# Two-layer relational graph convolution: a new order of layer 1's items, places fetched for 16 steps at once, and a ring of 24 one-hot rows

### What is the reference?

```python
def _rgcn_layer(x, src, dst, edge_type, w_rel, root, bias):
    seg = dst * NUM_REL + edge_type
    sums = segment_sum(x[src], seg, num_segments=N * NUM_REL)
    cnt = segment_sum(ones(seg.shape), seg, num_segments=N * NUM_REL)
    mean = (sums / maximum(cnt, 1.0)[:, None]).reshape(N, NUM_REL, -1)
    return einsum('nrd,rdo->no', mean, w_rel) + x @ root + bias

edge_type = argmax(edge_attr_42[:, 16:-16], axis=1)
h0 = maximum(layernorm(x), 0)
h = relu(_rgcn_layer(h0, src, dst, edge_type, w_rel1, root1, b1))
out = x + _rgcn_layer(h, src, dst, edge_type, w_rel2, root2, b2)
```

### What was edited?

In layer 1 each group of slots is followed by one group of nodes (before, by two and one in turn), so that 20 groups of nodes and the one after the last group of slots come at the end. TensorE's queue fetches the places of 16 steps, 32 values, in one fetch at the step where they begin; before, it fetched 8 values for a quad, in the middle of the quad before. The ring of one-hot rows has 24 rows; its second half shares memory with `dT`, so VectorE waits for the last product of the layer before it first writes there. The two bounds that VectorE waits on every third quad are packed in one word for two units, loaded once in two units.

```diff
+LOAD = 16
+LOADS = -(-STEPS // LOAD)
-O_RING = 12
+O_RING = 24
+O_OWN = 12
...
         order.append((True, e))
-        for _ in range(0 if e == EG - 1 else 2 - e % 2):
-            order.append((False, nodes[d]))
-            d += 1
+        order.append((False, nodes[d]))
+        d += 1
...
-        dT = sb("dT", [P, 2, GROUP])
+        one_hot = sb("one_hot", [P, O_OWN + 2 * K, P])
+        dT = one_hot[:, O_OWN:, :].rearrange("p (a k) n -> p a (k n)", a=2)
-        one_hot = sb("one_hot", [P, O_RING, P])
...
-            def one_hots(layer, q):
+            def one_hots(layer, q, word):
                 if q % 3 == 0:
                     u = q // 3 if layer == 0 else UNITS - 1 - q // 3
-                    need, clear = ((need_up, clear_up), (need_down, clear_down))[layer]
-                    groups = dve.value_load(need[0:1, u:u + 1], min_val=1, max_val=AG)
-                    fours = dve.value_load(clear[0:1, u:u + 1], min_val=1, max_val=BANKS)
-                    dve.wait_ge(S["ready"][layer], groups)
+                    if word is None or u % 2 == layer:
+                        word = dve.value_load(hold[0:1, layer, u // 2:u // 2 + 1], min_val=0, max_val=(1 << 31) - 1)
+                    held = word >> (16 * (u % 2))
+                    dve.wait_ge(S["ready"][layer], held & 255)
                     alone(dve, S["dve_ticks"])
-                    dve.wait_ge(S["clear"][layer], fours)
+                    dve.wait_ge(S["clear"][layer], (held >> 8) & 255)
                     alone(dve, S["dve_ticks"])
-                wait(dve, S["added"][layer], q - 2)
+                if q == O_OWN // 4:
+                    for h in range(2):
+                        dve.wait_ge(S[("M", "M2")[layer]][h], len((ITEMS1, ITEMS2)[layer]))
+                wait(dve, S["added"][layer], q - O_RING // 4 + 1)
...
-            def places_of(layer, q):
-                sq = q if layer == 0 else QUADS - 1 - q
+            def places_of(u):
                 _, at = nc.values_load_multi_w_load_instructions(
-                    step_at[0:1, 4 * sq:4 * sq + 4, :].rearrange("p s v -> p (s v)"), engines=[mybir.EngineType.PE],
-                    min_val=0, max_val=(4 * RING - 1) * C, skip_runtime_bounds_check_because="places modulo 32")
+                    step_at[0:1, LOAD * u:LOAD * u + LOAD, :].rearrange("p s v -> p (s v)"),
+                    engines=[mybir.EngineType.PE], min_val=0, max_val=(4 * RING - 1) * C,
+                    skip_runtime_bounds_check_because="places modulo 32")
                 return at
 
             def adds(layer):
-                after = places_of(layer, 0)
+                u = None
                 for q in range(QUADS):
-                    at = after
-                    pe.wait_ge(S["hot"][layer], q + 1)
                     for n, (k, b, step) in enumerate(quad_steps(layer, q)):
-                        v = 2 * (step % 4)
+                        if step // LOAD != u:
+                            u = step // LOAD
+                            at = places_of(u)
+                        if n == 0:
+                            pe.wait_ge(S["hot"][layer], q + 1)
+                        v = 2 * (step % LOAD)
                         ins = T.matmul(sums[:, bass.ds(at[v + 1], C)], one_hot[:, b, :], eg_flat[:, bass.ds(at[v], C)],
                                        start=False, stop=False, skip_group_check=True)
-                        if n == 1 and q + 1 < QUADS:
-                            after = places_of(layer, q + 1)
                     ins.then_inc(S["added"][layer], 1)
```

More of the change, by code:

```diff
@@ L230, in build @@
         exists, power, two = carve(LAST), carve(LAST), carve(2)
+        need_up, need_down, clear_up, clear_down = (carve(UNITS, I32) for _ in range(4))
+        unit_two = carve(2 * (UNITS + 1), I32).rearrange("p (w u) -> p w u", w=2)
         again = Arena(cand_words)
@@ L245, in build @@
         starts = sb("starts", [1, 2], I32)
-        step_at = sb("step_at", [1, STEPS, 2], I16)
-        clear_up, clear_down = sb("clear_up", [1, UNITS], I32), sb("clear_down", [1, UNITS], I32)
+        step_at = sb("step_at", [1, LOADS * LOAD, 2], I16)
+        hold = sb("hold", [1, 2, (UNITS + 1) // 2], I32)
         done_at = sb("done_at", [1, 2, (BANKS + 1) // 3], I32)
-        need_up, need_down = sb("need_up", [1, UNITS], I32), sb("need_down", [1, UNITS], I32)
         free_up, free_down = sb("free_up", [1, AG - 1], I32), sb("free_down", [1, AG - 1], I32)
@@ L907, in step_places @@
                 own.done(V.tensor_copy(row_c[o], row_b[o]))
-                V.tensor_scalar(step_at[:, :, 0], row_c[o], float(C), None, ALU.mult)
+                V.memset(step_at[:, STEPS:, :], 0)
+                V.tensor_scalar(step_at[:, 0:STEPS, 0], row_c[o], float(C), None, ALU.mult)
                 own.done(V.tensor_copy(row_b[o], b_of[o]))
@@ L911, in step_places @@
                 own.done(V.tensor_copy(row_c[o], row_b[o]))
[L912 to L923, removed]
@@ L924, in step_places @@
-                V.tensor_scalar(clear_up[:, :], clear_up[:, :], 1.0, None, ALU.add)
-                own.done(V.tensor_scalar(clear_down[:, :], clear_down[:, :], -1.0, float(BANKS), ALU.mult, ALU.add))
+                V.tensor_scalar(step_at[:, 0:STEPS, 1], row_c[o], float(C), None, ALU.mult)
+                V.tensor_copy(need_up[o], units(row_a)[:, :, 11])
+                V.tensor_copy(need_down[o], units(row_a)[:, :, 0])
+                V.tensor_copy(clear_up[o], units(b_of)[:, :, 11])
+                own.done(V.tensor_copy(clear_down[o], units(b_of)[:, :, 0]))
@@ new lines, in step_places @@
+                V.tensor_scalar(need_up[o], need_up[o], 3, None, ALU.logical_shift_right)
+                V.tensor_scalar(need_down[o], need_down[o], 3, None, ALU.logical_shift_right)
+                V.tensor_scalar(clear_up[o], clear_up[o], 2, None, ALU.logical_shift_right)
+                own.done(V.tensor_scalar(clear_down[o], clear_down[o], 2, None, ALU.logical_shift_right))
+                V.tensor_scalar(need_up[o], need_up[o], 1.0, None, ALU.add)
+                V.tensor_scalar(need_down[o], need_down[o], -1.0, float(AG), ALU.mult, ALU.add)
@@ new lines, in step_places @@
+                V.tensor_scalar(clear_up[o], clear_up[o], 256.0, 256.0, ALU.mult, ALU.add)
+                V.tensor_scalar(clear_down[o], clear_down[o], -256.0, 256.0 * BANKS, ALU.mult, ALU.add)
+                own.done(V.memset(unit_two[o], 0))
+                V.tensor_tensor(unit_two[o, 0, 0:UNITS], need_up[o], clear_up[o], ALU.add)
+                own.done(V.tensor_tensor(unit_two[o, 1, 0:UNITS], need_down[o], clear_down[o], ALU.add))
+                pairs = unit_two[o].rearrange("p w (u n) -> p w u n", n=2)
@@ L927, in step_places @@
+                own.done(V.tensor_scalar(hold[:, :, :], pairs[:, :, :, 1], 16, None, ALU.logical_shift_left))
+                own.done(V.tensor_tensor(hold[:, :, :], hold[:, :, :], pairs[:, :, :, 0], ALU.bitwise_or))
                 dve.wait_ge(S["ends_T"], 1)
@@ L1002, in one_hots, with all_one_hots @@
                 ins.then_inc(S["hot"][layer], 1)
-            for q in range(QUADS):
-                one_hots(0, q)
+                return word
+            def all_one_hots(layer):
+                word = None
+                for q in range(QUADS):
+                    word = one_hots(layer, q, word)
+            all_one_hots(0)
             def residual(n):
@@ L1038, in _ @@
             dve.wait_ge(S["added"][0], QUADS)
-            for q in range(QUADS):
-                one_hots(1, q)
+            all_one_hots(1)
         @block.scalar
```

### What did one profiled run look like?

How to read it: one execution, slowest core, us unless ns; L and a number is a source line. 1 busy time by engine, 2 the same in 40 slices (tenths; PEclk the granted TensorE clock), 3 DMA queues, 4 the chain that set the end, 5 groups by cost and what they waited for, 6 DMA issues and landing times.

```text
span 1659.6 us, 25553 instructions
## 1 busy us (share of the span) xinstructions
PE 1167.2 (70%) x6406; PEld 1015.1 (61%) x6406; DVE 894.0 (54%) x3216; ACT 709.7 (43%) x1773; POOL 824.0 (50%) x810
## 2 busy tenths in 40 slices
PE   0595777777796666676667788887766666666666
PEld 0364666777775655566556788777745555555555
DVE  6998999777744333433433565554423333333332
ACT  0595867999983222222222333332312222222221
POOL 0305887777155444353530777777447344443420
PEclk9997978999996555555665899988975555555565
DMA  7002666765433444332321666799825555333322
GB/s 190 20 1 77 181 180 199 243 196 172 136 108 118 153 153 153 117 99 92 98 87 73 190 204 202 219 311 303 277 86 163 149 143 149 103 97 92 90 76 76
DMA packets 211312, 239.58 MB, mean 144 GB/s; under 512 B 19120, under 2 KB 173162, under 8 KB 210922
## 3 DMA queue, kind: packets, MB, share of 16 engines
q1 hardware_dynamic: 185832, 185.99, 35.2%
q0 software_dynamic: 25344, 51.96, 12.5%
HBM read 139.20 MB, written 98.68 MB: 143 GB/s over the span
## 4 chain that ended last, share of the span: by engine, by line
PE 37%; issue 19%; POOL 8%; DMA 5%; DVE 0%; SPq 0%; ACT 0%; ACTq 0%; DVEq 0%; POOLq 0%
PE sums L1317 34%; POOL eg L567 8%; DMA xr<-pre 4%; PE sums L1197 2%; PE sums L1183 1%; DVE outr L1030 0%; DMA eg<-pre,src_pre 0%; DMA slots<-outr 0%; DMA pre<-acc 0%; SPq L370 0%; SPq L484 0%; DVE one_hot L1000 0%; ACT dT L1151 0%; ACT acc L1131 0%; DVE outr L1028 0%
## 5 line engine op out<-in xcount | busy, mean ns | idle before, releaser
L1317 PE MATMUL sums<-eg,one_hot 128*128 x2344 | 565.6, 417 | 279.0 <-issue 266.8
L1317 PEld LDWEIGHTS sums<-eg,one_hot 128*128 128x128 f32 x2344 | 487.5, 308 | 358.3 <-issue 358.3
L1000 DVE TENSOR_SCALAR one_hot<-n_no,near,inv 128x128 f32<-128x128 f32 x1172 | 328.5, 354 | 529.5 <-PE sums L1317 490.4
L567 POOL DMA_INDIRECT eg<-slots,place x392 | 373.2, 952 | 479.9 <-PE sums L1317 286.2
L1197 PE MATMUL sums<-w_all,dT 128*128 128x128 f32 (+1 forms) x2400 | 368.0, 307 | 87.6 <-ACT outr L1079 39.2
L1197 PEld LDWEIGHTS sums<-w_all,dT 128*128 128x128 f32 x2400 | 331.7, 205 | 120.1 <-issue 105.3
L1131 ACT ACTIVATE acc<-sums 128x512 f32<-128x512 f32 x196 | 117.0, 597 | 592.3 <-PE sums L1317 592.3
L567 POOL DMA_INDIRECT eg<-in_x,src_all x200 | 223.0, 1115 | 134.7 <-DVE src_all L743 70.6
L567 POOL DMA_INDIRECT eg<-pre,src_pre x200 | 208.6, 1043 | 115.4 <-issue 60.1
L1151 ACT ACTIVATE dT<-sums,b1c 128x512 f32<-128x512 f32 x150 | 95.6, 684 | 201.0 <-PE sums L1183 200.9
L1121 ACT ACTIVATE sums<-acc 128x512 f32<-128x512 f32 x196 | 116.7, 600 | 41.8 <-PE sums L1297 14.5
(11 more groups left out here) (198 smaller groups left out, 754.4 us busy)
## 6 DMA issues: line engine op xcount, KB each, us to landing
xr<-in_x SPq DMA_DIRECT2D x96, 512.0 KB, 5.0
slots<-outr SPq DMA_DIRECT2D x52, 512.0 KB, 3.3
pre<-acc SPq DMA_DIRECT2D x49, 512.0 KB, 2.9
out_rows<-acc SPq DMA_DIRECT2D x48, 512.0 KB, 3.3
pre<-outr SPq DMA_DIRECT2D x19, 512.0 KB, 3.7
acc<-pre SPq DMA_DIRECT2D x19, 512.0 KB, 5.3
xr<-pre SPq DMA_DIRECT2D x19, 512.0 KB, 7.8
spill<-outr SPq DMA_DIRECT2D x19, 512.0 KB, 4.9
```

The lines of the kernel that those rows point to most:

```text
L567: pool.indirect_dma_start(eg[:, e % 4, k, :], None, table, bass.IndirectOffsetOnAxis(ap=rows[:, K * e + k:K * e + k + 1], axis=0)).then_in ...
L1000: ins = V.tensor_scalar(one_hot[:, b, :], n_no[:, :], near[:, step:step + 1], inv[:, step:step + 1], ALU.is_equal, ALU.mult)
L1317: ins = T.matmul(sums[:, bass.ds(at[v + 1], C)], one_hot[:, b, :], eg_flat[:, bass.ds(at[v], C)], start=False, stop=False, skip_group_chec ...
```

### How long did it take before?

| what | before |
|---|---|
| time, median of 3 runs | 1662.78 us (1660.1 to 1664.8) |
| the profiled execution | 1661.63 us, its span 1659.6 us |
| mean granted clock of TensorE | 0.754 |
| TensorE busy | 1167.2 us (70%) |
| VectorE busy | 894.0 us (54%) |
| ScalarE busy | 709.7 us (43%) |
| GpSimd busy | 824.0 us (50%) |
| TensorE busy and its clock, 700 to 800 us | 70.40 us, 0.57 |
| the chain that ended last, by engine | PE 37%, issue 19%, POOL 8%, DMA 5% |

### What was expected?

The prediction took TensorE's own queue, with its fetches of places, to bound the additions. From 1663 us it took 90 for fewer fetches and added 7 for layer 1's order: 1580 us, range 1515 to 1680.

### Did it help?

Run time went up by 4.4%.

The changed kernel takes 1733.78 us, the median of 4 runs (1731.23 to 1737.29), against 1661.44 us before in the same comparison: 1.0437 times as long, 95% interval 1.0408 to 1.0466, so 72 us slower.

What follows compares the result with a forecast made beforehand.

Steps and rivals of the forecast that it cites:

- What bounds the additions: Additions, both layers: TensorE's own queue bounds, idle 279.0 us, 266.8 for "issue", the fetch in the gap; VectorE not waited for.
- taking most of a fetch as fixed cost: Additions: a fetch of 32 places leaves 2.4 us open against 3.6 us in four gaps, about 90 us saved.
- The rival named in the prediction: Additions: fetches cost near 0.2 us a place, 5 us stay open; about 1760 us, 1690 if half hides; slower 0.20.
- Nothing is fetched ahead any more: Additions: given as why a fetch of 32 places still leaves 2.4 us open; no separate size.
- The clock: Additions: granted clock stays 0.57; if denser work raised it, steps of 0.52 us would shrink and GpSimd's gathers bound next.
- Layer 1's order: Layer 1, one to one: ScalarE waits for gathers of x, more nodes stand at the end; 0 to 10 us lost.
- The gathers from the slots: Layer 1: begun at 470.85 before, they come some 35 us earlier, but the additions aren't quicker later.

### Why was the prediction wrong?

The forecast was 1580 us, 83 us faster; the kernel became 72 us slower, 1733.8 us. In the additions each step, one product that is added to a sum, needs two places, addresses that are known only at run time; four steps are a quad. The main cause: a fetch of such places into TensorE's registers has next to no fixed cost. TensorE's queue took at least 1.91 us for 8 places, 3.78 us for 16 and 7.53 us for 32, so some 0.23 us for each 16-bit place, and the same places took 651 us of fetches before and 660 us after. The larger fetches saved nothing and lost cover: each fetch hides only under the steps already queued, so four short ones hid some 1.3 us each and one long one 2.6 us in all. Measured, the idle time of the additions rose from 279.0 us in 294 gaps to 466.6 us in 74, and with the old fetch put back alone the time fell from 1733.8 to 1680.5 us.

- What bounds the additions. The prediction said TensorE's queue and its fetch, in the middle of a quad, and not VectorE's one-hot rows. Right: with the 24 rows and the old fetch the additions were idle 282.8 us, against 279.0 us with 12 rows. The trace of the kernel before shows how strictly the queue set the pace: three runs in a row start 2.52 and 2.51 us apart, although the first took 1.15 us at a granted clock of 1.00 and the second 2.07 us at 0.50. A faster step there only lengthened the gap behind it.

```profile
891.81 1.15 PE L1317 MATMUL sums<-eg,one_hot 128*128 x8 [1.19 <-issue]
894.33 2.07 PE L1317 MATMUL sums<-eg,one_hot 128*128 x8 [1.37 <-issue]
896.84 2.07 PE L1317 MATMUL sums<-eg,one_hot 128*128 x8 [0.44 <-issue]
```

- The failed step: "taking most of a fetch as fixed cost", so that one of 32 places would leave 2.4 us open. It left 6.3 us. The trace before already spoke against it: there a fetch of 8 places took 1.92 us in the median and a fetch of one 32-bit value on the same queue 0.30 us, so at most 0.3 of the 1.9 us could have been fixed, if the two kinds of fetch share that part. With nothing changed but the size, not made ahead, the mean gap was 1.0 us for 8 places, 2.4 us for 16 and 6.3 us for 32. The price is one for 16-bit values, not for registers: 16 registers filled from 32-bit words, of the same 64 bytes and at the same points, took at least 1.10 us, and that kernel took 1480.7 us. What makes a 16-bit value dearer is not shown. The Trainium skill, in "Runtime: NRT & Kernel Launch", section "Instruction fetch mechanics", gives about 200 ns a register for a register load, even in bulk. The page writes of loads from HBM (section "Terms"); of the loads from SBUF measured here, those of 16-bit values come near it (0.23 us each), and those of 32-bit words do not (0.30 us for one, 1.10 us for 16).
- The rival named in the prediction, a cost by the place near 0.2 us each with some 5 us left open, is what happened, and its chance of 0.20 was too small. That its time, 1690 to 1760 us, holds the result is in part luck: 6.3 us were left open and not 5, and the fall of 130 us in busy time, which it did not count, made up for it.
- "Nothing is fetched ahead any more" was counted as a loss of its own, and it is a small one: fetches of 8 places at the quad's own first step took 1687.9 us, those in the middle of the quad before 1680.5 us.
- The clock. The prediction let the granted clock stay at 0.57, and named denser work as the way it could rise. From 700 to 800 us it was 0.73, with TensorE busy 52.74 us in place of 70.40. After a gap of about 6 us a run of 16 steps begins at 0.50 (1.2 GHz) and the clock rises late in it; runs of four steps with short gaps were mostly at 0.50. The busy time of the additions fell by 130 us, of which some 55 us are the clock and some 75 us the starts and ends of fewer runs, an estimate from the records of the two traces. In "TensorE: Matmul & The Clock Gate", section "What's actually happening", the Trainium skill says that activity releases the throttle; the rise from 0.50 to 0.78 within an unbroken run agrees.
- Layer 1's order. Counted at 0 to 10 us lost, 7 in the sum; with the old order put back alone the kernel took 13.2 us less. The mechanism was right: VectorE waited 56.5 us for the gathers of x in place of 5.3 us, and ScalarE's busy time from 360 to 420 us fell from 59.10 to 54.56 us. The term was about half the size it had to be. The gathers from the slots came 28 us earlier (442.36 us, before 470.85; some 35 us were forecast) and no run shows a gain from it, as forecast.

The fetch (53.3 us) and the order (13.2 us) make 66.5 of the 72 us. The other 6 us are not settled: with the old order the additions still began some 5 us later than before, and neither the longer chain of small instructions that prepares the packed bounds nor the shared half of the ring was tried alone.

### What carries over to other kernels?

Before places are fetched in larger blocks, the cost has to be split into what a fetch costs and what each value costs. Two sizes give that split, and a trace of the kernel before can hold them: here fetches of one value and of eight stood in it. Where the cost goes by the value, load fewer and wider ones: two 16-bit places in one 32-bit word took 253 us off, while the same block of 16 steps with 16-bit places had added 53. By an estimate from 0.30 us for one 32-bit word and 1.10 us for 16, 32 places kept as 32-bit words would load in some 2 us and need no masks; that was not tried. The size of a block trades two things: larger fetches hide less (the additions were idle 295.6, 352.8 and 466.6 us with 4, 8 and 16 steps), but fewer and longer runs of TensorE are busy for less time (563.4, 471.8 and 435.5 us). Of the sizes tried, 8 steps were best: 1653.3 us, against 1687.9 for 4 and 1733.8 for 16.

### What did the runs show of the hardware?

- A load of TensorE's registers from SBUF took at least 1.91, 3.78 and 7.53 us for 8, 16 and 32 values of 16 bits, about 0.23 us for each. From 32-bit words it took at least 0.29 us for one register and 1.10 us for 16.
- Such a load left mean gaps of 1.0, 2.4 and 6.3 us between the multiplications, as the steps already queued hide only part of it (some 2.6 us of 8.9 in the changed kernel).
- The share of busy time alone does not order the granted clock: it was 0.57 with TensorE busy 70.40 of 100 us in runs of four steps, 0.73 with 52.74 in runs of 16, and 0.81 with 82.76 in runs of 16 with packed places.
